# First attention: mask added in the maximum, looks of two heads matched in width, three score banks; routing logits issued later; blank rows written in ten pieces

### Which function is being tuned?

```python
def attn_ref(x, ...):                       # B=4, S=1024, 16 heads, 4 key/value heads, D=16
    q = (x @ Wqa @ Wqb).reshape(b, s, H, D)
    kv = (x @ Wkva @ Wkvb).reshape(b, s, KVH, D, 2)
    k, v = (kv[..., 0], kv[..., 1])
    q = _rope(q)
    k = _rope(k)
    k = jnp.repeat(k, g, axis=2)
    v = jnp.repeat(v, g, axis=2)
    scores = jnp.einsum('bqhd,bkhd->bhqk', q, k) * scale
    scores = jnp.where(causal[None, None], -jnp.inf, scores)
    w = jax.nn.softmax(scores, axis=-1)
    out = jnp.einsum('bhqk,bkhd->bqhd', w, v).reshape(b, s, E)
    return out @ Wout + bout

def ffn_ref(hs, ...):                       # second attention (16 heads of 8, not causal), then 8 experts
    scores = jnp.einsum('bhsk,bhtk->bhst', Q[..., :KPH], K) / math.sqrt(KPH)
    attn = jax.nn.softmax(scores, axis=-1)
    ao = jnp.einsum('bhst,bhtv->bhsv', attn, V)
    mla_out = ao @ o_w + o_b
    probs = jax.nn.softmax(mla_out @ router_w + router_b, axis=-1)
    topw, topi = jax.lax.top_k(probs, TOPK)
    topw = topw / (topw.sum(-1, keepdims=True) + 1e-08)
    combine = jnp.sum(jax.nn.one_hot(topi, E, dtype=probs.dtype) * topw[..., None], axis=-2)
    h1 = jax.nn.gelu(jnp.einsum('bsd,edf->ebsf', mla_out, w1) + b1[:, None, None, :], approximate=False)
    h2 = jnp.einsum('ebsf,efd->ebsd', h1, w2) + b2[:, None, None, :]
    return hs + 0.3 * jnp.einsum('bse,ebsd->bsd', combine, h2)

h = _layernorm(x, axis=-1) * (1 + ca) + sa
x = x + ga * attn_ref(h, ...)
h = _layernorm(x, axis=-1) * (1 + cb) + sb
x = x + gb * ffn_ref(h, ...)
return x
```

### What was edited?

In a1 a look now covers two heads (two banks) and there are 24 instead of 48 in a unit. Looks that don't touch the diagonal are reduced by one TENSOR_REDUCE over both banks; on the diagonal VectorE runs one `tensor_tensor_reduce` for each head, which adds a mask tile from SBUF, writes the sum into SBUF and takes the maximum. The mask matmuls of the looks are gone. Looks are drawn in an order in which the look's number of keys equals the number of queries of the step beside it. Scores have three banks in a1 instead of four, so ScalarE takes three activations a step instead of two, and looks have two pairs of banks. In both attentions one item more is due in the first step of the weave, and the last item of a step comes behind the products with V. In a2 the routing logits are made behind those products, not in the turn, and four pieces of the folding of weights come ahead of the first look. The blank rows go out in ten DMAs of 1/10 each, at the first step of units 4 to 13 of a1.

```diff
@@ -43,6 +43,8 @@
 QUEUE = S // P
+PIECES = 10
+AHEAD = 4
 ROWS = NX * TOK + TILE
@@ -119,7 +121,7 @@
         self.mask_kq = ctx.enter_context(nc.sbuf_tensor("mask_kq", [P, 2, P], BF16))
-        self.mask_qk = ctx.enter_context(nc.sbuf_tensor("mask_qk", [P, 2, P], BF16))
+        self.mask_qk = ctx.enter_context(nc.sbuf_tensor("mask_qk", [P, TILE], F32))
@@ -215,18 +217,18 @@
                            pattern=[[-1, P]], channel_multiplier=1).then_inc(made, 1)
+        pool.affine_select(out=pr.mask_qk[:, TILE - P:], in_=pr.mask_qk[:, TILE - P:], compare_op=ALU.is_ge, fill=MASK,
+                           base=0, pattern=[[-1, P]], channel_multiplier=1).then_inc(made, 1)
...
             half = slice(r * HALF, (r + 1) * HALF)
-            pool.wait_ge(made, 5 + 5 * r)
+            pool.wait_ge(made, 6 + 3 * r)
             pool.affine_select(out=pr.ident16[half], in_=pr.ident16[half], compare_op=ALU.not_equal, fill=1.0, base=0,
...
                                    base=x * HALF, pattern=[[-1, P]], channel_multiplier=1).then_inc(made, 1)
-                pool.affine_select(out=pr.mask_qk[half, x], in_=pr.mask_qk[half, x], compare_op=ALU.is_ge, fill=MASK,
-                                   base=-x * HALF, pattern=[[1, P]], channel_multiplier=-1).then_inc(made, 1)
-        pool.wait_ge(made, 15)
+        pool.wait_ge(made, 12)
@@ -640,7 +642,7 @@
-def attention(pr, place, name, earlier, q, k, v, o, sums, rden, width, causal, scale, guest=None):
+def attention(pr, place, name, earlier, q, k, v, o, sums, rden, width, causal, scale, guest=None, aside=None, paired=False):
@@ -653,20 +655,30 @@
-    HALVES = ((0,), (1,)) if causal else ((0, 1),)
-    TURNS = 3 if causal else 2
-    RING = 4 if causal else 3
-    looks = [(l, i, c, rs) for l in range(SL) for i in range(QB) for c in range(TPB) for rs in HALVES
-             if not causal or c * TILE < (i + 1) * P]
-    NL = len(looks)
+    HALVES = ((0, 1),) if paired else ((0,), (1,))
+    TURNS = 2 if paired else 3
+    RING = 3 if paired else 4
+    EARLY = 4
+
+    def keys_of(i, c):
+        return min(TILE, (i + 1) * P - c * TILE) if causal else TILE
+
+    def queries_of(s):
+        t, kb = steps[s]
+        return TILE - max(0, kb * P - t * TILE) if causal else TILE
+
+    waiting = [(l, i, c, rs) for l in range(SL) for i in range(QB) for c in range(TPB) for rs in HALVES if keys_of(i, c) > 0]
+    NL = len(waiting)
     LPS = NL // L
     assert NL == LPS * L
-    EARLY = 4
+    looks = []
+    for j in range(NL):
+        wide = queries_of((j // LPS - EARLY) % L)
+        looks.append(waiting.pop([keys_of(i, c) for l, i, c, rs in waiting].index(wide)))
...
     order = list(range(LPS // 2)) + [TURN] + list(range(LPS // 2, NL))
-    due = [order[j * LPS:(j + 1) * LPS] for j in range(L)]
-    due[-1].append(order[-1])
+    due = [order[:LPS + 1]] + [order[j * LPS + 1:(j + 1) * LPS + 1] for j in range(1, L)]
     uses = [(u - 1 if m == TURN else u, m) for u in range(B * UPB + (2 if guest else 1)) for m in order
@@ -691,6 +703,7 @@
     top_lo = [sb(f"top_lo{g}", [HQ * QB, P], BF16) for g in range(UPB)]
+    summed = [sb(f"summed{n}", [P, TILE]) for n in range(4 if paired else 2)] if causal else None
     den = sb("den", [P, HQ * S // P])
@@ -893,8 +906,10 @@
                                        ACT.Exp, scale=scale).then_inc(exp_done.sem, 1)
-                        if guest and n == 0:
+                        if guest and n == 1:
                             guest.act(act, u, s, L, pair_of)
+                    if aside:
+                        aside(act, u, s)
                     if s == 0:
@@ -919,11 +934,18 @@
                 at = look_bank(u, m)
-                n = min(TILE, (i + 1) * P - c * TILE) if causal else TILE
+                n = keys_of(i, c)
                 dve.wait_ge(look_done.sem, look_done.at(u, m + 1))
...
                     dve.wait_ge(topped.sem, topped.at(u - 1, 1))
-                if len(rs) == 2:
+                if causal and c == i * P // TILE:
+                    dve.wait_ge(look_read.sem, look_read.at(u, m - 1))
+                    for r in rs:
+                        op = dve.tensor_tensor_reduce(summed[m % 2 * len(rs) + r * (len(rs) - 1)][:, 0:n], look[:, at + r * (len(rs) - 1), 0:n],
+                                                      pr.mask_qk[:, TILE - n:TILE], 1.0, LOW, ALU.add, ALU.max,
+                                                      peak[:, r, l, i, c:c + 1])
+                    op.then_inc(look_read.sem, 1)
+                elif len(rs) == 2:
                     dve.tensor_reduce(peak[:, :, l, i, c], look[:, at:at + 2, 0:n], AX.X, ALU.max).then_inc(look_read.sem, 1)
@@ -994,20 +1016,12 @@
                 bank = {r: look_bank(u, m) + n for n, r in enumerate(rs)}
-                n = min(TILE, (i + 1) * P - c * TILE) if causal else TILE
-                diag = causal and c == i * P // TILE
+                n = keys_of(i, c)
                 emptied(u, m)
...
                     mm = pe.matmul(look[:, bank[r], 0:n], Q[g][0][rows, l, i * P:(i + 1) * P],
-                                   K[g][0][rows, l % KL, c * TILE:c * TILE + n], start=True, stop=not diag)
-                if diag:
-                    for x in range(2):
-                        cols = slice(n - P + x * HALF, n - HALF + x * HALF)
-                        for r in rs:
-                            half = slice(r * HALF, (r + 1) * HALF)
-                            mm = pe.matmul(look[:, bank[r], cols], pr.mask_qk[half, x, :], pr.ident16[half, :],
-                                           start=False, stop=(x == 1))
+                                   K[g][0][rows, l % KL, c * TILE:c * TILE + n], start=True, stop=True)
                 mm.then_inc(look_done.sem, 1)
@@ -1017,7 +1031,7 @@
                 if guest:
-                    guest.pe(pe, u, pair_of(u), lambda pe: pe.wait_ge(rows_made.sem, rows_made.at(min(u, B * UPB - 1), 2)))
+                    guest.pe(pe, u, pair_of(u))
@@ -1050,10 +1064,13 @@
+            if guest:
+                for m in range(AHEAD):
+                    guest.fold(pe, m)
             for m in range(NL):
...
                 if guest:
-                    guest.fold(pe, m)
+                    guest.fold(pe, m + AHEAD)
             for u, m in at_start():
@@ -1078,7 +1095,7 @@
                         score(*ahead, 1)
-                    for v, m in soon[LPS - LPS // 4:]:
+                    for v, m in soon[LPS - LPS // 4:] if LPS > 2 else ():
                         use(v, m)
@@ -1088,6 +1105,10 @@
                     mm.then_inc(pv_done.sem, 1)
+                    for v, m in soon[LPS:] if LPS == 2 else ():
+                        use(v, m)
+                    if guest and s == L - EARLY:
+                        guest.late(pe, u + 1, pair_of(u + 1), lambda pe: pe.wait_ge(rows_made.sem, rows_made.at(min(u + 1, B * UPB - 1), 2)))
@@ -1486,7 +1507,7 @@
     cut = place("pre_cut", [P, FC, 2, E], F32R)
-    blanked = pr.sem("pre_blanked")
+    blanked = pr.blanked = pr.sem("pre_blanked")
     raw_in = pr.counter("pre_raw_in", 16)
@@ -1512,11 +1533,20 @@
-    @block.scalar
-    def _(act):
-        act.wait_ge(blanked, 4)
-        act.dma_start(pr.xs.rearrange("(n p) r -> p n r", p=P),
-                      blank[:].unsqueeze(1).broadcast_to([P, ROWS // P, ROW])).then_inc(pr.blank_out, 16)
+
+def blank_rows(pr):
+
+
+    rows = ROWS // PIECES
+
+    def piece(act, u, s):
+        n = u - UPB
+        if s == 0 and 0 <= n < PIECES:
+            act.wait_ge(pr.blanked, 4)
+            act.dma_start(pr.xs[n * rows:(n + 1) * rows, :].rearrange("(n p) r -> p n r", p=P),
+                          pr.blank[:].unsqueeze(1).broadcast_to([P, rows // P, ROW])).then_inc(pr.blank_out, 16)
+
+    return piece
@@ -1747,12 +1777,14 @@
-    def turn_tile(pe, n, transposed, sums, clear):
+    def turn_tile(pe, n, transposed):
         k = n % TPB
...
             pe.transpose(transposed[:, i * P:(i + 1) * P], on[k][:, i * P:(i + 1) * P], pr.ident[:])
-        clear(pe)
+
+    def logits_of(pe, n, sums):
+        k = n % TPB
         for i in range(BLK):
@@ -1826,10 +1858,16 @@
-        def pe(self, pe, w, pair, clear):
+        def pe(self, pe, w, pair):
             t = self.task(w)
             if t and t[1] < TPB:
-                turn_tile(pe, t[0] * TPB + t[1], pair[:, 1, :], pair[:, 0, P:P + BLK * NX], clear)
+                turn_tile(pe, t[0] * TPB + t[1], pair[:, 1, :])
+
+        def late(self, pe, w, pair, clear):
+            t = self.task(w)
+            if t and t[1] < TPB:
+                clear(pe)
+                logits_of(pe, t[0] * TPB + t[1], pair[:, 0, P:P + BLK * NX])
             elif t:
@@ -1895,7 +1933,7 @@
             pool.wait_ge(made, MADE)
-            pool.wait_ge(pr.blank_out, 16)
+            pool.wait_ge(pr.blank_out, 16 * PIECES)
@@ -1989,7 +2027,8 @@
             for k in range(TPB):
-                turn_tile(pe, start + k, turned_on[k], logits[k], lambda pe: None)
```

(13 more changed lines are left out.)

### What did one profiled run look like?

How to read it: one execution, slowest core, us unless ns; L and a number is a source line. 1 busy time by engine, 2 the same in 40 slices (tenths; PEclk the granted TensorE clock), 3 DMA queues, 4 the chain that set the end, 5 groups by cost and what they waited for, 6 DMA issues and landing times.

```text
span 1806.3 us, 33273 instructions
## 1 busy us (share of the span) xinstructions
PE 1558.0 (86%) x12278; PEld 704.4 (39%) x12278; DVE 1383.6 (77%) x2362; ACT 1157.7 (64%) x1760; POOL 294.1 (16%) x321
## 2 busy tenths in 40 slices
PE   6878989999999989899999999899899861899990
PEld 2333444545445367511222222122222211788880
DVE  5888868888888357699999998999899712455556
ACT  2551656666676724427888887787788870687870
POOL 2332220000000012040000000300030014244440
PEclk8895989999999999998999999999999995899995
DMA  3449993232231356642111211211121007487767
GB/s 110 124 125 300 301 264 75 54 76 61 68 73 27 109 169 215 181 174 63 30 36 42 52 29 29 52 53 31 29 52 33 8 21 272 135 261 249 235 214 293
DMA packets 217360, 213.41 MB, mean 118 GB/s; under 512 B 93731, under 2 KB 175673, under 8 KB 213237
## 3 DMA queue, kind: packets, MB, share of 16 engines
q1 hardware_dynamic: 174956, 164.74, 31.6%
q0 software_dynamic: 8768, 28.98, 4.3%
q10 hardware_dynamic: 33480, 17.62, 4.2%
HBM read 124.99 MB, written 85.74 MB: 117 GB/s over the span
## 4 chain that ended last, share of the span: by engine, by line
PE 39%; DVE 30%; DMA 9%; issue 6%; SPq 3%; ACT 2%; POOL 2%; DVEq 0%; ACTq 0%; POOLq 0%
DVE a_peak L927 19%; PE bank L1088 12%; PE bank L1041 11%; PE bank L1002 7%; DMA ys<-p_y,p_to 6%; DVE a_peak L929 5%; ACT a_prob L894 1%; PE bank L2250 1%; SPq L771 1%; PE bank L1807 1%; POOL ys L2114 1%; DMA a_Q<-a_top_lo 1%; PE bank L1009 1%; PE bank L1809 1%; POOL xs L1739 1%
## 5 line engine op out<-in xcount | busy, mean ns | idle before, releaser
L894 ACT ACTIVATE a_prob<-bank 128x512 f32<-128x512 f32 (+3 forms) x1152 | 824.0, 764 | 306.2 <-PE bank L1049 150.7
L927 DVE TENSOR_REDUCE a_peak<-bank 128x2 f32<-128x1024 f32 x512 | 603.1, 1219 | 48.4 <-PE bank L1002 39.6
L1041 PE MATMUL bank<-a_Q,a_K 50*128 50x512 bf16 (+7 forms) x2560 | 498.9, 352 | 37.4 <-ACT a_prob L894 14.9
L1002 PE MATMUL bank<-a_K,a_Q 48*128 48x512 bf16 (+3 forms) x1792 | 466.0, 371 | 42.7 <-DVE a_peak L927 18.9
L1088 PE MATMUL bank<-a_prob,a_V 128*9 128x512 f32 (+4 forms) x3584 | 433.9, 556 | 4.6 <-ACT a_out L884 3.2
L929 DVE TENSOR_REDUCE a_peak<-bank 128x1 f32<-128x512 f32 (+3 forms) x768 | 377.4, 551 | 76.0 <-PE bank L1009 46.4
L1041 PEld LDWEIGHTS bank<-a_Q,a_K 50*128 50x128 bf16 (+1 forms) x2560 | 153.5, 94 | 394.9 <-ACT a_prob L894 303.1
L1002 PEld LDWEIGHTS bank<-a_K,a_Q 48*128 48x128 bf16 x1792 | 112.4, 94 | 285.5 <-DVE a_peak L929 125.5
L2250 PE MATMUL bank<-p_weights,p_hidden 128*128 128x512 f32 x368 | 134.2, 398 | 0.8 <-DVE p_hidden L2185 0.8
L1739 POOL DMA_INDIRECT xs<-p_row,p_slot x64 | 61.6, 962 | 409.0 <-DVE p_carry L1730 390.7
L2114 POOL DMA_INDIRECT ys<-p_y,p_to x92 | 96.3, 1047 | 139.4 <-DVE p_y L2193 124.7
(11 more groups left out here) (249 smaller groups left out, 1445.1 us busy)
## 6 DMA issues: line engine op xcount, KB each, us to landing
p_weights<-wcat SPq DMA_DIRECT2D x23, 1536.0 KB
xs<-blank ACTq DMA_DIRECT2D x1, 17160.0 KB, 134.6
q<-p_part SPq DMA_DIRECT2D x24, 384.0 KB, 3.2
p_x<-in_L_attn_x SPq DMA_DIRECT2D x16, 512.0 KB, 6.0
wcat<-pre_cut POOLq DMA_DIRECT2D x8, 1024.0 KB, 9.5
p_pair<-ys SPq DMA_DIRECT2D x16, 512.0 KB, 10.3
a_Q<-q SPq DMA_DIRECT2D x96, 64.0 KB
a_Q<-q SPq DMA_DIRECT2D x32, 192.0 KB
```

What stands on the lines that cost most here:

```text
L894: act.activation(prob[s % 2][:, items[0]:items[-1] + 1, off:], scores[:, at:at + len(items), off:], ACT.Exp, scale=scale).then_inc(exp_don ...
L927: dve.tensor_reduce(peak[:, :, l, i, c], look[:, at:at + 2, 0:n], AX.X, ALU.max).then_inc(look_read.sem, 1)
L1002: mm = pe.matmul(look[:, bank[r], 0:n], Q[g][0][rows, l, i * P:(i + 1) * P], K[g][0][rows, l % KL, c * TILE:c * TILE + n], start=True, sto ...
L1041: mm = pe.matmul(scores[:, bank[x], off:], K[g][e][rows, x // 2 % KL, kb * P:(kb + 1) * P], Q[g][e][rows, x // 2, t * TILE + off:(t + 1) * ...
```

### How fast was the old version?

| what | us |
|---|---|
| median of 3 runs | 1811.14 (1804.67 to 1815.94) |
| the profiled execution's own time | 1808.13 |
| its span | 1806.3 |
| PE busy | 1558.0 (86%) |
| DVE busy | 1383.6 (77%) |
| ACT busy | 1157.7 (64%) |

### What did the forecast say?

The prediction took TensorE and VectorE to limit the steady first attention by turns. From 1811 us it took 15 (units), 9 (blank rows) and 3 (folding and logits) to reach 1784 us, range 1752 to 1822.

### What happened to the run time?

Slower: a run takes 1.8% more time than it did.

The changed kernel takes 1844.51 us (median of four runs, 1833.75 to 1848.01) against 1810.31 us before; the ratio is 1.0179, with a 95% interval of 1.0126 to 1.0232. It is slower, by 1.3 to 2.3%. Each ratio here is taken over the executions within 1.5% of the fastest of their kernel. The profiled execution took 1843.18 us, with a span of 1841.3 us against 1806.3 us.

A forecast was written before the change was run, and what follows sets the result against it.

The forecast's parts named there:

- The unit of the first attention: Steady first attention: 27.5 us expected, 1 us less a unit, 15 us over 15 units.
- the price of three banks: First attention, ScalarE: a third activation adds 0.16 us in a full step, leaving ScalarE near 22 us a unit.
- The masks and the matched widths: First attention: fewer TensorE matmuls; matched widths take out part of the 4 us a unit in which VectorE idles.
- 2 us of mask matmuls: First attention, TensorE: 64 mask matmuls of looks a unit go; as they overlap others, counted as 2 us a unit.
- pairs of looks reduced by one instruction: First attention, VectorE: sixteen off-diagonal looks of 683 ns become eight pairs of 1219 ns, 1.2 us less.
- the named danger: First attention: fused add and maximum 0.1 us dearer, unit 30.5 us, total 1829 us; slower by over 1% given 0.12.
- the prediction's sum: First attention: VectorE stays near 24 us a unit if the 32 diagonal reductions cost what a reduction costs.
- The blank rows: Early first attention: 12 us lost while they fill the DMA engines; pieces of about 13 us bring 9 us back.
- The second attention: Second attention: earlier folding and later logits give about 3 us.

### Why was the prediction wrong?

**The outcome and its main cause.** 1784 us were forecast (1752 to 1822), and 1844.51 us were measured, where the kernel before took 1810.31 us. The unit of the first attention (the work on four heads of one batch) was forecast to fall from 28.52 to 27.5 us and rose to 30.43 us. The cause is the change from four score banks to three, with scores and activations in groups of two heads, one and one. With four banks put back, and with them looks (the score products that VectorE only takes maxima of) of one head, the unit was 27.47 us and the kernel took 1775.19 us, 0.9792 of the kernel before (0.9738 to 0.9847). With three banks alone put into the kernel before, the unit was 31.91 us. Between the changed kernel's profile and that with four banks lie 69.7 us: 51.3 us are in the first attention, and 21.0 us in the last unit of the second, which ran at a low clock in the former alone.

**The step that failed: the price of three banks.** The prediction priced them as ScalarE's busy time, 0.16 us a full step, and found ScalarE at 22 of 28 us. As busy time that was near (its own terms add up to 21.1 us, and 21.1 us were measured, 19.2 us before), and a third activation alone cost 0.19 us a unit. What it left out is the dependence that a ring of three makes inside a step of four heads: the fourth head has to use a bank that a head of the same step has just left, and the next step's third head needs the fourth's. In the trace TensorE scores the fourth head at 455.92 us, ScalarE, idle for 0.59 us by then, takes its exponential from 456.56, and TensorE's last score ahead of the next products waits until 457.21 for the bank. In 270 us scores waited 31.1 us for ScalarE, 11.2 us before, not counting those right behind products with V. TensorE's idle time a unit went from 0.8 to 2.4 us; with four banks it was 0.7 us. With the exponentials of single heads cut to 128 queries, on the same banks, the unit fell to 28.83 us, so 1.6 of the 2.96 us hang on how long these exponentials take. Steps without any look show the same: from the last maxima to the last product with V it took 37.2 us against 28.1 us, before and with four banks.

**What of the rest is shown.** The remaining 1.4 us a unit are not settled. TensorE's busy time a unit is 28.0 us with three banks and 26.8 us with four, which could point to single heads that use one half of the rows. But with the short exponentials, on the same matmuls, it was 27.1 us, so most of that excess goes with the waits, and 1.1 of the remaining 1.4 us are idle time of TensorE. With three banks in the kernel before it was the other way: 3.1 us more busy time and 0.3 us more idle. All of this is read from modelled ends, and no run isolates it. Swapping the order of the matmuls inside a group of two heads changed nothing (28.53 us).

**The masks and the matched widths: right in kind, the size in part by luck.** 1 us a unit was forecast, and 1.05 us came (28.52 to 27.47 us) where the three banks didn't take it back. But the terms behind that 1 us were off. TensorE was to lose 2 us of mask matmuls a unit, and its busy time fell by 0.9 us (27.7 to 26.8 us). VectorE was to gain 1.2 us from pairs of looks reduced by one instruction, which had no part in the 1.05 us, as they need the pairs of banks that three score banks make room for. With them VectorE's busy time a unit was 24.4 us, without them 24.9 us. The 1.2 us came from durations, 683 ns each, but single reductions that followed each other started 0.60 us apart before (median of 143), so two took 1.20 us against 1.22 us for a pair. That gain was bought with 2.96 us. How much of the 1.05 us is masks and how much matched widths was not isolated.

**The fused add and maximum: the named danger was none.** The way to a slower kernel that the prediction named was an instruction 0.1 us dearer than a reduction, with a unit of 30.5 us. The unit came near that figure for another reason. The instruction took 686 ns on 512 columns against 683 ns, and VectorE's busy time a unit stayed at 24.4 us (24.5 us before), as the prediction's sum had it. By the Trainium skill, page "VectorE: DVE Perf Modes", section "Two Vector instructions with no wait between them", an operation that writes out its accumulator is two instructions, the main one and an accumulator read. The trace agrees: each is followed by a read of 83 ns. It overlaps the next operation (main ones start 0.61 us apart on 512 columns).

**The blank rows: right in kind, forecast too small.** 12 us were held to be lost while the one transfer ran, and 9 us were to come back. The one transfer of the kernel before landed at 270.9 us. There the first four units took 131.37 us, 17.3 us more than four steady ones; after the change, 125.27 us, 3.6 us more than four steady ones. So 13.7 us came back. No run has the ten pieces alone, but the kernel before with three banks alone, and with the one transfer, lost 23.8 us on its first four units. The ten pieces land in 8.7 us each, where about 13 us were forecast, and units with one (30.43 us, one of them 30.70 us) are as long as units without.

**The second attention: forecast too small, and lost by the clock.** Its body became 11.9 us shorter; 3 us were forecast. But its last unit ran at a granted clock of 0.50 (1.2 GHz) instead of 1.00 (2.4 GHz) in the profiled execution and took 72.3 instead of 50.3 us. With the second attention's changes alone the kernel took 1816.62 us, ratio 1.003 (0.9999 to 1.0062): no gain. A fall of the clock was in no sum of the prediction. The clock fell there too in the profiled execution with the routing logits put back (1861.02 us), and in that with the old second attention behind the new first one (1862.22 us), each above the median of its kernel; it stayed up in the profiles of other kernels of both kinds, so its cause stays open. Of the 35.0 us between the two profiles, 22.0 us lie in that unit. The three banks account for 51 us between the first maxima and the last product of the first attention, 497.5 us against 446.2 us with four banks, and against 473.2 us in the kernel before. The body of the second attention gave 11.9 us back.

### What carries over to other kernels?

Before a ring of buffers gets smaller, follow one buffer through a step: if the last item of a step needs what the first items have just left, the latency of the other engine enters every step, though that engine is far from full (ScalarE at 70%). And ask whether the parts of a change can stand apart: here, with four score banks and looks of one head, the rest made the kernel 2% faster, and three banks were taken for pairs of looks that gave VectorE 0.5 us a unit. A gain of one stage can be lost to a low granted clock in another stretch (22.0 us here), so look at the clock by stretch before believing a total. And before a wait in a profile is taken for lost time, look whether the engine was busy with something else meanwhile: 60.0 us of the 91.1 us at the head of the list were.

### What did the runs show of the hardware?

- Matmuls in different halves of the rows need not start in the order of the program: in the kernel after, a look's matmul in rows 0 to 47 started at 455.93 us, ahead of the second matmul of the fourth head in the other half, which stands before it in the program and started at 456.15 us, behind the first in its half (455.92 us). It fits this that the order of heads within a group costs nothing (28.53 against 28.52 us a unit).
- Products with V of two heads, each in its own 32 output rows, take 0.97 us, as those of four do (0.98 us). Putting one other matmul group between them raised a unit from 30.43 to 39.95 us. By the Trainium skill, page "TensorEngine Tiling (Array Packing)", section "Key Properties", matmuls on different tiles of the array can run in parallel; the trace agrees for four heads.
- The same stream of matmuls of the second attention's last unit ran at a granted clock of 0.50 from 1453 us on in one execution (259 matmuls in 74 us, 62.93 us busy) and at 1.00 in another, with the old first attention (258 in 53 us, 38.38 us busy). It cost 22.0 us.
